# First x piece on ScalarE's queue; second products in y's own PSUM bank, eight banks, eight row blocks woven

### Which function is being tuned?

```python
s = sigmoid(w)[:, None]
agg = relu((adj @ x) @ W_agg)          # adj 8192x8192, x 8192x128, W_agg 128x128
out = layernorm(x + s * agg + (1 - s) * x, axis=-1)   # eps 1e-5
```

### What was edited?

Three things change. The first piece of x (256 KB) is issued by ScalarE on its own queue as its first instruction, and SyncE begins with the first unit of adj. The four 128x128 second products of a block are written into that block's own y bank, once y has been copied out; the two banks of `agg` become banks seven and eight of y, and a later block's first product waits for the gate of the bank's former block instead of its copy. Eight blocks instead of six go through the first half of x together, then two, three and three through the second half.

```diff
@@ -31,10 +31,10 @@
 
 
 
-WOVEN = 6
+WOVEN = 8
+TOGETHER = (range(0, 2), range(2, 5), range(5, WOVEN))
 ORDER = [(b, g) for g in range(GROUPS // 2) for b in range(WOVEN)] + \
-        [(b, g) for g in range(GROUPS // 2, GROUPS) for b in range(WOVEN // 2)] + \
-        [(b, g) for g in range(GROUPS // 2, GROUPS) for b in range(WOVEN // 2, WOVEN)] + \
+        [(b, g) for blocks_ in TOGETHER for g in range(GROUPS // 2, GROUPS) for b in blocks_] + \
         [(b, g) for b in range(WOVEN, BLOCKS) for g in range(GROUPS)]
 UNITS = len(ORDER)
 
@@ -43,7 +43,8 @@
 X_PIECE = {n: g for n, (b, g) in enumerate(ORDER) if b == 0}
 
 
-BANKS = 6
+
+BANKS = 8
 
 
 def bank_of(b):
@@ -74,7 +75,7 @@
 for block_ in range(BLOCKS):
     BEGINS.append(max([UNTIL[block_] + RING] + [begins + SPACING for begins in BEGINS[-1:]]))
 
-assert all(BEGINS[b] < ORDER.index((b + BANKS, 0)) for b in range(BLOCKS - BANKS))
+assert all(BEGINS[b] + AT.gate < ORDER.index((b + BANKS, 0)) for b in range(BLOCKS - BANKS))
 assert AT.store <= SPACING
 
 
@@ -87,10 +88,10 @@
 KEEP_UNIT = 64
 assert KEEP_UNIT < BEGINS[0]
 
-LAST_BANK = bank_of(LAST)
 
 HALF_BANKS = (bank_of(LAST - 3), bank_of(LAST - 2))
-SPARE_BANKS = (bank_of(LAST - 5), bank_of(LAST - 4))
+AGG_BANKS = tuple(bank_of(LAST - 4 - t) for t in range(TILES))
+assert BEGINS[LAST - 1] + AT.gate < UNITS - HALVED_ROWS
 
 
 def build(nc, adj_groups, x_rows, gate_w, w_agg, out_rows):
@@ -137,9 +138,10 @@
         y_acc = psum("y_acc", [D, BANKS, BLOCK])
 
 
-        agg = psum("agg", [P, TILES, BLOCK // 2])
-        last_agg = [agg[:, 0, 0:D], y_acc[:, SPARE_BANKS[0], 0:D],
-                    agg[:, 2, 0:D], y_acc[:, SPARE_BANKS[1], 0:D]]
+        def agg_of(b, t):
+            if b == LAST:
+                return y_acc[:, AGG_BANKS[t], 0:D]
+            return y_acc[:, bank_of(b), t * D:(t + 1) * D]
 
         adj_landed = [semaphore(f"adj_landed{s}") for s in range(SLOTS)]
         ones_ready = semaphore("ones_ready")
@@ -218,7 +220,7 @@
                   .then_inc(x_landed[n % X_SLOTS], 16)
 
             for n in range(UNITS):
-                if n in X_PIECE:
+                if n in X_PIECE and n > 0:
                     load_x(X_PIECE[n])
                 if n == UNITS - 1:
                     load_pieces(n, last_piece_landed)
@@ -277,8 +279,7 @@
 
             def gate_tile(b, t):
                 parity = b % 2
-                source = last_agg[t] if b == LAST else agg[:, t, 0:D]
-                nc.scalar.activation(rows[parity][:, t, :], source, ACT.Relu,
+                nc.scalar.activation(rows[parity][:, t, :], agg_of(b, t), ACT.Relu,
                                      scale=gate[:, b, t:t + 1]).then_inc(gated_ready, 1)
 
             def rows_stored(b):
@@ -332,6 +333,9 @@
                 act.dma_start(out_rows[b], rows[b % 2].rearrange("p t d -> p (t d)"))\
                    .then_inc(out_stored[b % 2], 16)
 
+
+            act.dma_start(x_stage[:, 0, :, :].rearrange("p t d -> p (t d)"), x_rows[0])\
+               .then_inc(x_landed[0], 16)
 
             act.wait_ge(eps_ready, 1)
             nc.scalar.activation(guess[:, 0:1], eps[:, 0:1], ACT.Copy)
@@ -542,17 +546,15 @@
         @block.tensor
         def _(pe):
 
-            def second_product(first, end, last=False):
+            def second_product(b, first, end):
                 for t in range(first, end):
-                    nc.tensor.matmul(last_agg[t] if last else agg[:, t, 0:D], y_t[:, t, :], weights[:, :],
+                    nc.tensor.matmul(agg_of(b, t), y_t[:, t, :], weights[:, :],
                                      start=True, stop=True).then_inc(agg_ready, 1)
 
             def end_block(b):
+
                 pe.wait_ge(y_copied, TILES * (b + 1))
-                if b > 0:
-
-                    pe.wait_ge(gated_ready, TILES * b)
-                second_product(0, TILES)
+                second_product(b, 0, TILES)
 
             def multiply(n, b, g, stop_at=CHUNKS, size=GROUP_CHUNKS):
 
@@ -568,7 +570,7 @@
 
                 if g == 0 and b >= BANKS:
 
-                    pe.wait_ge(y_copied, TILES * (b - BANKS + 1))
+                    pe.wait_ge(gated_ready, TILES * (b - BANKS + 1))
                 if with_x:
                     pe.wait_ge(x_high_ready, x_before + GROUP_CHUNKS)
                 for piece in pieces:
@@ -587,6 +589,8 @@
 
             def multiply_halves():
                 first_unit = UNITS - HALVED_ROWS
+
+                pe.wait_ge(gated_ready, TILES * LAST)
                 for half in (0, 1):
                     for n in range(first_unit, UNITS):
                         for c in range(GROUP_CHUNKS):
@@ -594,10 +598,8 @@
                             if half == 0 and c % EDGE == 0:
                                 pe.wait_ge(low_ready, GROUP_CHUNKS * n + c + EDGE)
                             if half == 1 and n == first_unit and c == GROUP_CHUNKS - 1:
-
                                 pe.wait_ge(half_summed, HALF_TILES)
-                                pe.wait_ge(gated_ready, TILES * LAST)
-                                second_product(0, HALF_TILES, last=True)
+                                second_product(LAST, 0, HALF_TILES)
                             part = slice(c * BLOCK + half * HALF, c * BLOCK + (half + 1) * HALF)
                             for k, (x_part, adj_part) in enumerate(
                                     ((x_high, adj_high), (x_high, adj_low), (x_low, adj_high))):
@@ -610,8 +612,7 @@
 
             pe.wait_ge(ones_ready, 1)
             for n in range(WARM_UPS):
-                warm = nc.tensor.matmul(agg[:, 0:2, :].rearrange("p t d -> p (t d)"),
-                                        adj_low[:, RING - 1, 0:P],
+                warm = nc.tensor.matmul(y_acc[:, BANKS - 1, :], adj_low[:, RING - 1, 0:P],
                                         adj_low[:, RING - 1, 0:BLOCK], start=True, stop=True)
             warm.then_inc(warmed_up, 1)
             for n, (b, g) in enumerate(ORDER[:UNITS - HALVED_ROWS]):
@@ -624,7 +625,7 @@
             multiply_halves()
             for t in range(HALF_TILES, TILES):
                 pe.wait_ge(half_summed, t + 1)
-                second_product(t, t + 1, last=True)
+                second_product(LAST, t, t + 1)
 
         @block.gpsimd
         def _(pool):
```

### Where does the old version spend its time?

One profiled execution on the slowest core, in us unless ns is written; L12 is line 12 of the kernel. 1 busy time (PEld: TensorE's weight loads), 2 busy tenths in 40 slices (PEclk: granted clock), 3 DMA queues, 4 the chain that ended last, 5 costly groups with the idle time before them and its releaser, 6 DMA issues.

```text
span 724.9 us, 8576 instructions
## 1 busy us (share of the span) xinstructions
PE 716.5 (99%) x3236; PEld 595.6 (82%) x3236; DVE 639.8 (88%) x601; ACT 556.8 (77%) x480; POOL 50.7 (7%) x20
## 2 busy tenths in 40 slices
PE   8999999999999999999999999999999999999996
PEld 6888888888888888888888888888888888888886
DVE  6899998999998999899988889989898989889895
ACT  6778887778788787777878778787887777777773
POOL 0000000000001101011010101101010001010010
PEclk9999999999999999999999999999999999999999
DMA  8999999999999999999999999999999999999930
GB/s 367 421 420 419 420 421 419 414 419 418 419 423 420 421 423 420 419 369 404 369 386 384 363 415 363 394 378 367 416 357 412 366 422 364 389 397 356 413 115 28
DMA packets 42088, 277.47 MB, mean 383 GB/s; under 512 B 4800, under 2 KB 5184, under 8 KB 9408
## 3 DMA queue, kind: packets, MB, share of 16 engines
q1 hardware_dynamic: 39888, 273.01, 93.9%
q10 hardware_dynamic: 2160, 3.93, 1.4%
HBM read 272.73 MB, written 4.19 MB: 382 GB/s over the span
## 4 chain that ended last, share of the span: by engine, by line
PE 98%; DMA 1%; DVE 1%; ACT 0%; issue 0%; SPq 0%; ACTq 0%; DVEq 0%
PE y_acc L565 95%; PE agg L547 2%; DMA adj_raw<-adj_groups 1%; PE y_acc L604 1%; DVE x_stage L403 0%; ACT adj_high L246 0%; DVE stats L422 0%; ACT x_stage L281 0%; DVE moments L425 0%; ACT x_stage L327 0%; SPq L217 0%; DVE half_var L450 0%; DVE x_stage L501 0%; DVE product L490 0%; DVE x_stage L479 0%
## 5 line engine op out<-in xcount | busy, mean ns | idle before, releaser
L374 DVE TENSOR_TENSOR adj_low<-adj_raw,adj_high 128x2048 fp32r<-128x2048 f32 (+1 forms) x300 | 585.1, 1978 | 71.4 <-ACT adj_high L246 66.9
L246 ACT ACTIVATE adj_high<-adj_raw 128x2048 fp32r<-128x2048 f32 (+1 forms) x300 | 493.4, 1664 | 144.2 <-PE y_acc L565 100.0
L565 PE MATMUL y_acc<-adj_high,x_high 128*128 128x512 f32 x1016 | 280.0, 391 | 1.2 <-ACT adj_high L246 1.2
L565 PE MATMUL y_acc<-adj_high,x_low 128*128 128x512 f32 x1016 | 278.4, 389 | 0.0
L565 PE MATMUL y_acc<-adj_low,x_high 128*128 128x512 f32 x1016 | 271.7, 389 | 0.0
L565 PEld LDWEIGHTS y_acc<-adj_high,x_low 128*128 128x128 f32 x1016 | 190.7, 188 | 39.7
L565 PEld LDWEIGHTS y_acc<-adj_low,x_high 128*128 128x128 f32 x1016 | 190.6, 188 | 39.8 <-DVE adj_low L374 0.4
L565 PEld LDWEIGHTS y_acc<-adj_high,x_high 128*128 128x128 f32 x1016 | 189.6, 188 | 40.1 <-issue 1.6
L639 POOL TENSOR_TENSOR residual<-x_high,x_low 128x512 f32<-128x512 f32 x16 | 50.5, 3155 | 645.8 <-DVE rows L403 245.2
L547 PEld LDWEIGHTS agg<-weights,y_t 128*128 128x128 f32 x124 | 16.3, 191 | 1.8 <-DVE y_t L398 0.6
L312 ACT ACTIVATE rows<-rows,shift,rstd 128x128 f32<-128x128 f32 x32 | 13.2, 485 | 5.3 <-DVE shift L470 5.3
(11 more groups left out here) (37 smaller groups left out, 65.9 us busy)
## 6 DMA issues: line engine op xcount, KB each, us to landing
adj_raw<-adj_groups SPq DMA_DIRECT2D x255, 1024.0 KB, 8.4
x_stage<-x_rows SPq DMA_DIRECT2D x16, 256.0 KB, 17.2
out_rows<-rows ACTq DMA_DIRECT2D x8, 256.0 KB, 7.1
out_rows<-x_stage ACTq DMA_DIRECT2D x7, 256.0 KB, 7.3
adj_raw<-adj_groups SPq DMA_DIRECT2D x2, 512.0 KB, 5.6
out_rows<-x_stage SPq DMA_DIRECT2D x2, 128.0 KB, 1.7
weights<-w_agg SPq DMA_DIRECT2D x1, 64.0 KB, 16.6
gate_logits<-gate_w SPq DMA_DIRECT2D x1, 32.0 KB, 16.9
```

The source lines that it names most:

```text
L246: nc.scalar.activation(adj_high[:, ring_slot, part], adj_raw[:, slot, part], ACT.Copy).then_inc(high_ready, end - first)
L374: nc.vector.tensor_tensor(adj_low[:, n % RING, part], adj_raw[:, n % SLOTS, part], adj_high[:, n % RING, part].bitcast(F32), ALU.subtract)\
L565: return nc.tensor.matmul(y_acc[:, bank_of(b), :], x_part[:, x_before + c, :], adj_part[:, n % RING, c * BLOCK:(c + 1) * BLOCK], start=sta ...
```

### How fast was the old version?

| | before |
|---|---|
| time, median of 3 | 726.63 us (726.62 to 726.66) |
| profiled execution: its time, its span | 726.65 us, 724.9 us |
| TensorE matmul busy | 716.5 us (99%) |
| VectorE busy | 639.8 us (88%) |
| ScalarE busy | 556.8 us (77%) |
| granted TensorE clock, mean | 0.998 |
| HBM read, written | 272.73 MB, 4.19 MB |

### What was expected?

The prediction took TensorE's chain of products to bound the kernel from 7.38 us on, leaving only the start to move the end. It added 0.6 us for a late x piece to 726.6 us: 727.2 us, range 726.2 to 728.9.

### Did it help?

The edit hardly moved the run time (+0.27%).

The kernel takes 728.96 us (median of 10, 727.41 to 729.31) against 726.67 us before (median of 10): a ratio of 1.0027, 95% interval 1.0019 to 1.0034. The quotient of the two medians is 1.0032, 2.29 us.) Its executions lie on two levels: eight at 728.88 to 729.31 us, with a mean granted clock of 0.996 or 0.997, and two at 727.41 and 727.51 us, with 0.999 and 0.998. The profiled one took 729.16 us, with a span of 727.4 us against 724.9 before. Busy times hardly move: TensorE 718.3 us, VectorE 638.9, ScalarE 556.3.

What follows compares the result with a forecast made beforehand.

Steps and rivals of the forecast that it cites:

- Where the kernel is bound: Chain stays on TensorE from 7.38 us to the last block's epilogue; only the start or a new gap moves the end.
- Second products in y's bank: Same instructions as before; the wait for the gate that goes away has no time of its own in TensorE's waits.
- Weaving eight blocks: Second half of x: blocks 0 and 1 want 2.36 MB in 5.4 us, a little over 420 GB/s; buffered units hide it.
- the 0.2 us a pair: Second half of x: transfers about 0.2 us short for each of eight pairs, which the buffered units should hide.
- Why the piece is late: At the start, the x piece shares DMA engines with 1 MB units; 256 KB stores beside them take 7.1 us.
- the time of the piece alone: At the start, 2.75 us for the x piece alone, against 7.1 us for 256 KB stores beside 1 MB units.
- How late: Landing between 6 and 7.9 us starts TensorE 0.6 to 2.5 us later; near 6 us likeliest.
- The term for a landing near 6 us: At the start, the x piece's 0.63 us split follows the adj unit, adding 0.6 us to 726.6 us.
- The likeliest case: The x piece lands late, near 6 us: 726.6 + 0.6 = 727.2 us, within 0.2%.
- The way to a slower time: Piece takes 7.1 us or more, split until 8.6 us, first product near 9.9 us: 729.1 us; slower given 0.15.

Runs made afterwards that it cites:

- One program: Changed kernel with SyncE holding the first adj unit back until the x piece has landed; 728.76 us once, then 730.10, 731.26, 730.52 and 731.33 us.

### Why was the prediction half right?

**The main cause.** The change costs 2.3 us (726.67 to 728.96 us, ratio 1.0027, interval 1.0019 to 1.0034), and all of it hangs on moving the first x piece to ScalarE's queue. With the piece alone put back, eight banks and eight woven blocks kept, the kernel took 726.89 us, ratio 0.9995 (0.9984 to 1.0006). With the piece alone moved, it took 727.4 to 727.7 us in six of ten executions and 728.8 to 729.1 us in four. The piece then shares the DMA engines with the adj units and lands 5.97 us after its issue, so that the first product starts at 8.53 us instead of 7.38: 1.15 us of the profiled execution. The longer idle stretch before it, 2.01 us instead of 1.24, then lets TensorE's clock fall: from 9.2 to about 12.7 us the granted clock was 0.5 (1.2 GHz), worth 1.4 us. One execution was profiled; by their times and mean clocks eight of ten went this way. With six more warm-up products, which kept TensorE busy until 8.05 us, all ten executions took 727.33 to 727.68 us.

**Where the kernel is bound: right.** The prediction said that the chain stays on TensorE from the first product to the last block, so that only the start, or a new gap, can move the end. The chain after the change is the same products, from 13 us on at the same 0.2267 us each, with the end 2.5 us later because 2.5 us were lost ahead of that.

**Second products in y's bank: right.** They were said to cost nothing: the four of a block take 0.89 us of the chain in both kernels, and the wait that went away had no time of its own.

**Weaving eight blocks: right.** Up to 0.2 us short for each of eight pairs of units, hidden by buffered units, was expected. From 180 to 225 us ScalarE's splits waited 10.0 us on TensorE and on no transfer, where they had waited 5.7 us on transfers before. adj was further ahead than it had been. TensorE waited for neither, so the outcome is as said; the 0.2 us a pair itself shows in no row.

**Why the piece is late: right.** The prediction read this from the 256 KB stores on the same queue, which took 7.1 us beside the adj units. Alone on ScalarE's queue, with the first adj unit held back, the piece landed in 2.43 us; the 2.75 us that the prediction called the time of the piece alone were from issue to use, ahead of adj on one queue. Beside adj, the trace counts 117 packets of x and 115 of adj from 2.7 to 5.7 us, 0.24 MB against 0.93 MB: turns are taken by the packet, and a 2 KB packet of x waits for an 8 KB packet of adj each time. That alone isn't all of it, as the packets of x also began late, only 2 of them by 2.7 us. The Trainium skill, "DMA: Bandwidth & Descriptors", section "Queues, rings and completion order", says that each engine goes round the queues that have work, draining one packet of some 9 to 17 descriptors before it switches. A descriptor there is one packet of the trace here. The turns are as it says. Their grain here is finer: the piece has 128 rows of 2 KB, 8 for each of 16 engines, which would all have gone in one turn, and the counts of the trace show one for one instead.

**How late: too small.** The term for a landing near 6 us was 0.6 us. The piece landed at 6.71 us, its split and the adj split followed, and the first product was 1.15 us late. With only the piece moved it landed 5.64 us after its issue and the first product was 0.81 us late. The order of the waits was right: landing, split of x, split of adj, first product. The error is in the landing time that was taken as likeliest, near the low end of the prediction's own 6 to 7.9 us.

**The clock: missed.** The sum had no term for what a longer idle stretch does to TensorE's clock, and this is the larger one, 1.4 us. The kernel before already carried twelve warm-up products up to 6.1 us and an idle stretch of 1.24 us behind them; that was the row to ask what 2 us would do. The changed kernel with eighteen warm-ups shows that the gap matters: the clock rose at 6.2 us there and at 5.8 us with twelve, ahead of the end of the warm-ups both times, and with the gap filled all ten executions were rid of the loss. The kernel before with nine warm-ups and the x piece on time loses about as much, 728.04 us at the median (ratio 1.0015, 1.0006 to 1.0025), but in its profile the clock had not risen before 10.3 us at all: its pairs of products take 1.05 to 1.19 us from the first one on. That is the other half of the missing term, warm-ups that stop too early. The Trainium skill, "TensorE: Matmul & The Clock Gate", section "What's actually happening", says that a gate halves the array's clock by how busy it has lately been; the granted clock of 0.51 from 9.2 to 11.5 us behind an idle stretch of 2.01 us agrees.

**The sum.** The likeliest case was 727.2 us; the median came out 1.8 us above it, at 728.96 us, just past the end of the stated range, 728.9. The two executions at 727.41 and 727.51 us, which weren't profiled, agree with the 727.50 us of the run with longer warm-ups, where only the late piece cost time; they are near what the prediction described. The way to a slower time that it named, a landing only at 7.9 us that makes 729.1 us, gives nearly the measured time, but by a cause that didn't occur: the piece landed at 6.71 us, and the clock did the rest. That the number is near is luck. (Its own terms, 7.9 us, two splits of 0.63 and 1.06 us and 0.14 us of issue, put the first product nearer 9.8 us than 9.9.)

**What stays open.** What decides, in an execution, whether the clock falls. One program ran once without the fall (728.76 us, idle for 2.23 us) and once with it (730.10 us, idle for 2.49 us). The traces give a hint: the warm-ups start at the same 1.5 us everywhere, but the clock first rises at another moment in each, with twelve or more of them between 5.0 and 7.6 us. In the two profiles with a fall TensorE was idle for 2.0 and 2.4 us after that rise, in the five without one for 1.6 us or less. In the 728.76 us execution the rise came only at 7.6 us, inside the idle stretch. Seven profiles don't make a rule. With only the piece moved four of ten executions were on the higher level, with the whole change eight of ten; with ten each, the difference may be chance. The kernel before isn't free of such executions either: 45 of 48 took 726.52 to 727.03 us, one 727.64 us, and two 729.25 and 730.21 us at a mean granted clock of 0.996. None of these three was profiled.

### What carries over to other kernels?

A small load that everything waits for gains nothing from a queue of its own while large transfers start on another: issued first on the shared queue it was in use 2.75 us after its issue, on its own queue beside 1 MB units it took 5.6 to 6.0 us. On a kernel that is TensorE-bound from its first product on, sum the start in two terms, the delay itself and what the idle stretch does to the clock, and let the warm-up products reach as far as the first real one when that moves. Look at the durations of the warm-ups too: if the last of them still runs at half pace, the real products may begin at half pace as well, as they did behind nine warm-ups.

### What did the runs show of the hardware that was not expected?

- Two queues shared the DMA engines by packets and not by bytes: 117 packets of 2 KB against 115 of 8 KB in the same 3 us.
- TensorE's clock turned a delay of 1.15 us into a loss of 2.5 us in the profiled execution, and it did so in some executions and not in others of the same program.
- The moment at which TensorE's clock first rises differs between executions that warm up alike: twelve warm-ups that all start at 1.5 us turned fast near 5.0 us in one profile and near 5.8 us in another, and in a third all twelve still took 628 ns or more.
- The granted clock of the view doesn't show the slow start. With nine warm-ups it reads 1.00 from 8.5 to 9.2 us, while a pair of products took 1.05 us, as long as the pairs at a granted clock of 0.5: the first clock record of that trace lies only at 10.4 us, where the products turn fast. The Trainium skill, "TensorE: Matmul & The Clock Gate", section "Seeing it yourself", warns that the clock events in traces were seen to be unreliable. In the eight traces here each first record agrees with the durations of the products; it is the stretch ahead of it that has to be read from the durations.
